# Two expert stages of an eight-stage network: scales and bias in two row groups, branch matmuls reordered, weight quantization and norms placed elsewhere

### Which function is being tuned?

```python
scores = softmax(xt @ gate_w.T)
weights, idx = top_k(scores, 2)
xs = xt[:, None, :] * weights[:, :, None]
for e in range(8):
    mask = (idx == e)
    h  = silu(xs @ w1[e].T + b1[e])
    x2 = h @ w2[e].T + b2[e]
    x3 = xs @ w3[e].T + b3[e]
    y  = y + sum(x2 * x3 * mask, axis=1)
z = silu(xt @ sw1.T) * (xt @ sw2.T) @ sw3.T
return y + z
```

### What was edited?

The bias rows (24 of them) move from rows 24 to 47 to rows 32 to 55, and the scale and bias matmuls each read only their own 24 rows instead of all 48. The scale of unit u + 2 is issued next to the bias of unit u, and the bias now opens the accumulation that w3 closes. The last term of a block's sum is added by TensorE in the output instead of by GpSimd (four more FP32 matmuls per block), with the shared expert's part first. The transpose of the routing gets bank 6, the second gate bank 7. The norms of a finished block are spread over several units, their transposes come later, and the weights are quantized in the first expert stage.

```diff
     def chosen(b):
-        made, bk = S["f_rowt"], b % 2
+        made, bk = S["f_rowt"], 6 if b else 0
@@ def scale(u)
-        pe.matmul(bank(M, bk), M.sel_e[:, e, :], M.f_ST[:, 512 * b:512 * b + 512], ...)
+        pe.matmul(bank(M, bk), M.sel_e[0:24, e, :], M.f_ST[0:24, 512 * b:512 * b + 512], ...)
+    def bias(u):
+        b, e = u // 8, u % 8
+        take(pe, M, 4)
+        if u == 0:
+            pe.wait_ge(S["f_bias"].sem, S["f_bias"].at())
+        pe.matmul(bank(M, 4), M.f_B3[32:56, e, :], M.f_ST[32:56, 512 * b:512 * b + 512], start=True, stop=False)
@@ def up(u)
-        pe.matmul(bank(M, 4), M.f_w3[:, e, :], M.f_XS[:, x, :], start=True, stop=False)
-        pe.matmul(bank(M, 4), M.f_B3[:, e, :], M.f_ST[:, 512 * b:512 * b + 512], start=False, stop=True)...
+    def gated(u):
+        e, made, x = u % 8, S["f_up"], u % 3
+        pe.matmul(bank(M, 4), M.f_w3[:, e, :], M.f_XS[:, x, :], start=False, stop=True)...
@@ def output(b)
-        pe.wait_ge(S["f_y"].sem, S["f_y"].at(n, 8 * b + 7))
         for j in range(4):
-            pe.matmul(o, M.f_G[:, i, 0, tk], M.f_sw3[:, 0, :], start=True, stop=False)
-            pe.matmul(o, M.f_G[:, i, 1, tk], M.f_sw3[:, 1, :], start=False, stop=False)
-            m = pe.matmul(o, M.f_Y[:, i, tk], M.ident[:, :], start=False, stop=True)
+            for c in range(2):
+                pe.matmul(o[j], M.f_G[:, i, c, tok[j]], M.f_sw3[:, c, :], start=(j == 0 and c == 0), stop=False, ...)
+        pe.wait_ge(S["f_y"].sem, S["f_y"].at(n, 8 * b + 6))
+        for j in range(4):
+            pe.matmul(o[j], M.f_Y[:, i, tok[j]], M.ident[:, :], start=False, stop=False, ...)
+        pe.wait_ge(S["f_tt"].sem, S["f_tt"].at(n, 8 * b + 7))
+        for j in range(4):
+            m = pe.matmul(o[j], M.f_TT[:, (8 * b + 7) % 3, tok[j]], M.ident[:, :], start=False, stop=True, ...)
@@ TensorE's loop
     for u in range(34):
         if u < 32:
             up(u)
+            if u < 30 and u % 8 != 6:
+                scale(u + 2)
+            bias(u)
+            gated(u)
+        if 1 <= u <= 32:
+            down(u - 1)
+        if u == 11:
+            turn_tensor(pe, S, M, n, 3, 7, M.XN, (S["normed"], (n, 3)))
         if u == 12:
-            turn_tensor(pe, S, M, n, 3, 7, M.XN, (S["normed"], (n, 3)))
-        if u == 15:
             gate(1, 12, 16)
         if u % 8 == 5 and u // 8 + 1 < 4:
             chosen(u // 8 + 1)
-        if u + 2 < 32:
+        if u < 30 and u % 8 == 6:
             scale(u + 2)
-        if 1 <= u <= 32:
-            down(u - 1)
@@
-        if u >= 13 and u % 8 == 5:
-            if n == 1:
-                turn_tensor(pe, S, M, 2, u // 8 - 1, 7, M.XN, ...)
-            else:
-                turn_tensor(pe, S, M, 4, u // 8 - 1, 7, M.XM, ...)
-        if n == 3 and u in (24, 25, 27):
-            quant_weights_tensor(pe, S, M, (24, 25, 27).index(u))
+        if n == 1 and u >= 14 and u % 8 == 6:
+            turn_tensor(pe, S, M, 2, u // 8 - 1, 7, M.XN, ...)
+        if n == 3 and u in (16, 24, 31):
+            b = (u - 9) // 8
+            turn_tensor(pe, S, M, 4, b, 7, M.XM, ...)
+        if n == 1 and u in (27, 28, 29):
+            quant_weights_tensor(pe, S, M, u - 27)
@@ VectorE's loop
-        if u % 8 < 4 and u // 8 + 1 < 4:
-            if u == 16:
-                gate(1, 12, 16)
-                share(1, 12, 16)
-            choose(u // 8 + 1, u % 8)
-        if u % 8 == 5 and u // 8 + 1 < 4:
-            stacked(u // 8 + 1)
+        b, e = u // 8, u % 8
+        if u == 16:
+            share(1, 12, 16)
+        if b < 3:
+            if e in (0, 1, 3, 4):
+                choose(b + 1, (0, 1, 3, 4).index(e))
+            elif e == 6:
+                stacked(b + 1)
         if u + 2 < 32:
             scale(u + 2)
+        if n == 3 and u in (17, 25):
+            turn_affine(dve, S, M, b - 2)
         if 1 <= u <= 32:
             down(u - 1)
+        if u == 13:
+            gate(1, 12, 16)
@@
-        if u >= 10 and u % 8 == 2:
-            leave(u // 8 - 1)
-        if u >= 12 and u % 8 == 4:
-            enter(u // 8 - 1)
-        if u >= 13 and u % 8 == 5 and n == 3:
-            turn_affine(dve, S, M, u // 8 - 1)
+        if u >= 8:
+            if e == 2:
+                leave(b - 1)
+            elif e == 3:
+                norm_mean(dve, S, M, n + 1, b - 1)
+            elif e == 4:
+                norm_refine(dve, S, M, n + 1, b - 1)
+            if e == (4 if again(u) else 5):
+                norm_scale(dve, S, M, n + 1, b - 1, M.X, M.XN)
+            elif e == (5 if again(u) else 6) and n == 3:
+                norm_front(dve, S, M, 5, b - 1, M.XN)
+            elif e == (6 if again(u) else 7) and n == 3:
+                norm_back(dve, S, M, 5, b - 1, M.XN, M.XM)
...
-        if n == 3 and u in (6, 7, 14, 15, 22, 23):
-            quant_weights_vector(dve, S, M, (6, 7, 14, 15, 22, 23).index(u))
+        if n == 3 and u == 32:
+            turn_affine(dve, S, M, 2)
+        if n == 1 and u in (2, 5, 7, 15, 23, 24):
+            quant_weights_vector(dve, S, M, (2, 5, 7, 15, 23, 24).index(u))
@@ GpSimd's loop
-        if u >= 10 and e == 2:
+        if b and e == 3:
             norm_root(pool, S, M, n + 1, b - 1)
-            if n == 3:
-                norm_root(pool, S, M, 5, b - 1)
+        if b and n == 3 and e == (5 if again(u) else 6):
+            norm_root(pool, S, M, 5, b - 1)
+        if e < 7:
...
```

More of the change, by code:

```diff
@@ L823, in expert_bias, with again @@
 def expert_bias(dve, S, M):
-    v, made, pm = S["vec"], S["f_bias"], M.part_e
-    hb, mb, r, r2, hi, mid = M.f_hb, M.f_mb, M.f_r, M.f_r2, M.f_hi, M.f_mid
+    v, made = S["vec"], S["f_bias"]
+    hb, mb, r, r2, hi, mid, b3, pm = (t[32:56, :] for t in (M.f_hb, M.f_mb, M.f_r, M.f_r2, M.f_hi, M.f_mid, M.f_b3, M.part_e))
     dve.wait_ge(S["in_zero"].sem, 48)
-    dve.tensor_copy(hb[:, :], M.f_b3[:, :]).then_inc(v.sem, v.tick())
+    dve.tensor_copy(hb, b3).then_inc(v.sem, v.tick())
     dve.wait_ge(v.sem, v.n)
-    dve.tensor_tensor(r[:, :], M.f_b3[:, :], hb[:, :], ALU.subtract).then_inc(v.sem, v.tick())
+    dve.tensor_tensor(r, b3, hb, ALU.subtract).then_inc(v.sem, v.tick())
     dve.wait_ge(v.sem, v.n)
-    dve.tensor_copy(mb[:, :], r[:, :]).then_inc(v.sem, v.tick())
+    dve.tensor_copy(mb, r).then_inc(v.sem, v.tick())
     dve.wait_ge(v.sem, v.n)
-    dve.tensor_tensor(r2[:, :], r[:, :], mb[:, :], ALU.subtract).then_inc(v.sem, v.tick())
-    dve.tensor_scalar(hi[:, :], hb[:, :], pm[:, 0:1], None, ALU.mult).then_inc(v.sem, v.tick())
+    dve.tensor_tensor(r2, r, mb, ALU.subtract).then_inc(v.sem, v.tick())
+    dve.tensor_scalar(hi, hb, pm[:, 0:1], None, ALU.mult).then_inc(v.sem, v.tick())
     dve.wait_ge(v.sem, v.n)
-    dve.scalar_tensor_tensor(mid[:, :], mb[:, :], pm[:, 1:2], hi[:, :], ALU.mult, ALU.add).then_inc(v.sem, v.tick())
+    dve.scalar_tensor_tensor(mid, mb, pm[:, 1:2], hi, ALU.mult, ALU.add).then_inc(v.sem, v.tick())
     dve.wait_ge(v.sem, v.n)
-    dve.scalar_tensor_tensor(r[:, :], r2[:, :], pm[:, 2:3], mid[:, :], ALU.mult, ALU.add).then_inc(v.sem, v.tick())
+    dve.scalar_tensor_tensor(r, r2, pm[:, 2:3], mid, ALU.mult, ALU.add).then_inc(v.sem, v.tick())
     dve.wait_ge(v.sem, v.n)
     for e in range(8):
-        dve.tensor_scalar(M.f_B3[:, e, :], r[:, :], pm[:, 3 + e:4 + e], None, ALU.mult).then_inc(made.sem, made.tick())
+        dve.tensor_scalar(M.f_B3[32:56, e, :], r, pm[:, 3 + e:4 + e], None, ALU.mult).then_inc(made.sem, made.tick())
     made.counts[()] = made.n
+def again(u):
+    return u >= 24
 def ffn_tensor(pe, S, M, n):
@@ L849, in gate @@
     def gate(part, a, z):
-        made = S["f_gate"]
-        take(pe, M, 0)
+        made, bk = S["f_gate"], 7 * part
+        take(pe, M, bk)
         for t in range(a, z):
@@ L854, in gate @@
                 pe.wait_ge(xnt.sem, xnt.at(n, t // 4))
-            m = pe.matmul(bank(M, 0, 8, 8 * t), M.XNT[:, 128 * t:128 * t + 128], M.f_gate[:, :], start=True, stop=True)
+            m = pe.matmul(bank(M, bk, 8, 8 * t), M.XNT[:, 128 * t:128 * t + 128], M.f_gate[:, :], start=True, stop=True)
         m.then_inc(made.sem, made.tick(n, part))
-        M.freed[0] = (S["f_shift"], (n, part))
+        M.freed[bk] = (S["f_shift"], (n, part))
     def shared(b, c, one, two):
@@ L873, in chosen @@
         for j in range(4):
-            pe.transpose(pt[0:48, 128 * j:128 * j + 128], M.f_PK[:, 4 * b + j, :, :].rearrange("p a h -> p (a h)"),
+            pe.transpose(pt[0:56, 128 * j:128 * j + 128], M.f_PK[:, 4 * b + j, :, :].rearrange("p a h -> p (a h)"),
                          M.identb[:, :]).then_inc(made.sem, made.tick(n, b))
@@ L882, in scale @@
             pe.wait_ge(S["f_st"].sem, S["f_st"].at(n, b))
-        pe.matmul(bank(M, bk), M.sel_e[:, e, :], M.f_ST[:, 512 * b:512 * b + 512], start=True, stop=True).then_inc(made.sem, made.tick(n, u))
+        pe.matmul(bank(M, bk), M.sel_e[0:24, e, :], M.f_ST[0:24, 512 * b:512 * b + 512], start=True, stop=True).then_inc(made.sem, made.tick(n, u))
```

(123 more changed lines are left out.)

6 lines of the change are left out of this document (2 added, 4 removed).

### Where does the old version spend its time?

One profiled execution on the slowest core, in us unless ns is written; L12 is line 12 of the kernel. 1 busy time (PEld: TensorE's weight loads), 2 busy tenths in 40 slices (PEclk: granted clock), 3 DMA queues, 4 the chain that ended last, 5 costly groups with the idle time before them and its releaser, 6 DMA issues.

```text
span 1213.9 us, 16784 instructions
## 1 busy us (share of the span) xinstructions
PE 1002.8 (83%) x6199; PEld 596.3 (49%) x6199; DVE 840.5 (69%) x1985; ACT 389.1 (32%) x638; POOL 350.0 (29%) x354
## 2 busy tenths in 40 slices
PE   8889899789998877699779766999998657988476
PEld 3434444324433655443334324776776435767254
DVE  6578887566554667766776498655955995688895
ACT  2435445333332343332323163121211222321121
POOL 5552222113233343212222341101020343242232
PEclk9899999889999687889899887899999886986777
DMA  5352222100000000000000000000000000000000
GB/s 130 102 160 61 60 55 78 61 31 1 1 0 1 1 1 1 1 1 1 1 0 1 0 1 3 1 1 1 1 1 1 0 1 1 2 2 2 0 10 26
DMA packets 11533, 24.33 MB, mean 20 GB/s; under 512 B 1323, under 2 KB 7635, under 8 KB 11315
## 3 DMA queue, kind: packets, MB, share of 16 engines
q1 hardware_dynamic: 11152, 22.28, 6.3%
q10 hardware_dynamic: 294, 0.91, 0.3%
HBM read 15.68 MB, written 7.34 MB: 19 GB/s over the span
## 4 chain that ended last, share of the span: by engine, by line
PE 58%; DVE 30%; issue 5%; ACT 3%; POOL 3%; DMA 1%; DVEq 0%; SPq 0%; ACTq 0%; POOLq 0%
PE ps L903 5%; PE ps L890 4%; PE ps L895 4%; PE ps L328 3%; PE ps L278 2%; PE ps L2198 2%; DVE a_MN L482 2%; DVE XN L131 2%; PE ps L2375 2%; PE ps L2217 2%; PE ps L1911 2%; PE ps L1865 2%; PE ps L1908 2%; PE ps L298 2%; PE ps L1197 1%
## 5 line engine op out<-in xcount | busy, mean ns | idle before, releaser
L1149 POOL TENSOR_TENSOR f_Y<-f_Y,f_TT 128x512 f32<-128x512 f32 x56 | 71.0, 1267 | 178.9 <-DVE f_TT L1037 178.9
L482 DVE TENSOR_REDUCE a_MN<-ps 128x1 f32<-128x384 f32 (+3 forms) x154 | 93.6, 638 | 29.5 <-PE ps L281 28.0
L105 POOL TENSOR_TENSOR rs<-t,mhalf 128x4 f32<-128x4 f32 x37 | 37.5, 1014 | 187.8 <-DVE t L94 187.5
L1114 ACT ACTIVATE f_HH<-ps,pack_zero 128x512 f32<-128x512 f32 x64 | 44.0, 687 | 135.2 <-PE ps L890 135.2
L162 DVE TENSOR_TENSOR X<-ps,X 128x512 f32<-128x512 f32 x32 | 22.0, 687 | 91.4 <-PE ps L1921 48.6
L903 PE MATMUL ps<-f_HH,pack_zero 128*128 128x512 f32 x128 | 74.6, 666 | 5.7 <-DVE f_TT L1037 5.7
L1028 DVE TENSOR_TENSOR f_XS<-ps,XNT 128x512 f32<-128x512 f32 x64 | 43.9, 689 | 48.4 <-PE ps L883 48.2
L622 ACT ACTIVATE a_PT<-ps 128x1024 f32<-128x1024 f32 x56 | 57.4, 1025 | 61.4 <-PE ps L298 61.3
L2198 PE MATMUL ps<-pack_one,XNT 128*128 128x352 f32 x128 | 52.5, 562 | 22.2 <-DVE q_HH L2247 22.0
L890 PE MATMUL ps<-f_XS,pack_zero 128*128 128x512 f32 x128 | 69.3, 624 | 1.1 <-DVE f_XS L1028 1.1
L1037 DVE SCALAR_TENSOR_TENSOR f_TT<-ps,pack_zero,f_X 128x512 f32<-128x512 f32 x64 | 47.9, 749 | 31.7 <-PE ps L903 31.7
(11 more groups left out here) (326 smaller groups left out, 2376.8 us busy)
## 6 DMA issues: line engine op xcount, KB each, us to landing
scratch<-a_parts SPq DMA_DIRECT2D x16, 384.0 KB, 3.8
a_QS<-scratch SPq DMA_DIRECT2D x14, 288.0 KB
a_KS<-scratch SPq DMA_DIRECT2D x42, 96.0 KB
pack_one<-in_one SPq DMA_DIRECT2D x1, 2679.5 KB, 9.1
pack_zero<-in_zero SPq DMA_DIRECT2D x3, 884.5 KB, 4.5
X<-in_x SPq DMA_DIRECT2D x4, 256.0 KB, 10.4
out_x<-X SPq DMA_DIRECT2D x4, 256.0 KB, 2.1
a_QS<-a_MT SPq DMA_DIRECT2D x42, 4.0 KB
```

The lines of the kernel that those rows point to most:

```text
L482: dve.tensor_reduce(M.a_MN[:, n % 2, ti, h0:h0 + k], bank(M, M.bank["a_max", n, jj], 128 * (ti + 1) * k).rearrange("p (a c) -> p a c", a=k ...
L1149: pool.tensor_tensor(M.f_Y[:, i, :], M.f_Y[:, i, :], M.f_TT[:, u % 3, :], ALU.add).then_inc(made.sem, made.tick(n, u))
```

### How long did it take before?

| what | value |
|---|---|
| time, median of 3 runs | 1213.12 us (1211.0 to 1213.93) |
| profiled execution, own time / span | 1215.62 us / 1213.9 us |
| TensorE, VectorE, ScalarE, GpSimd busy in the span | 83%, 69%, 32%, 29% |
| first expert stage: first w1 matmul to last residual | 250.2 to 397.9 us |
| second expert stage: the same | 530.8 to 697.2 us |
| VectorE busy with the weights' quantization, all in the second expert stage | 16.9 us |
| mean granted TensorE clock, as a share of full | 0.879 |

### What was predicted before the run?

Both expert stages were taken as bound by TensorE's program order, with losses where it waits between units. Terms 18 + 4 + 11 + 8 + 2 - 5 - 3 = 35 us, taken as 31, gave 1182 us, 8 in 10 between 1170 and 1195.

### Did it help?

Run time went down by 2.8%.

The changed kernel takes 1176.91 us (median of 4 runs, 1175.12 to 1182.91) beside 1212.09 us for the kernel before on the same chip: 35.2 us less, ratio 0.9717 with a 95% interval of 0.9679 to 0.9755 (the 35.2 us are between the medians, the ratio is of the means). The forecast was 1182 us, 1170 to 1195.

A forecast was written before the change was run, and what follows sets the result against it.

The forecast's parts named there:

- About 18 us of TensorE's waits in the second stage, and 4 us of matmuls at a lower clock, would go.: Second expert stage: spreading norms over units and later transposes remove about 18 of 20 us of waits, plus 4 us slow matmuls.
- The waits came from GpSimd, which stood behind its second root while the block's sum waited.: Second expert stage: waits for twice-normalized blocks, 9.9 us, come from GpSimd's order, with a 5.06 us gap in the chain.
- Matmuls in separate row groups run at the same time, 52 pairs, 11 us.: Both expert stages: the 0.21 us scale matmul runs beside the bias in another row group; 26 pairs per stage give 11 us.
- The tails give back 8 us for two stages, and four more matmul pairs in six other outputs cost 5 us.: Stage ends: GpSimd's 1.27 us addition and eight of twelve small matmul pairs leave the tail; extra pairs elsewhere cost 5 us.
- The first stage takes the weights' 16.9 us of VectorE work almost for free, 3 us.: First expert stage: slack nearly hides 16.9 us of VectorE weight work, 3 us allowed; about 2 us of routing waits go.
- the strongest way to the other side: First stage: weight parts up to 3.3 us delay scaled tokens, clock halves, row groups overlap nothing; near 1220 us; slower 0.03.
- The sum.: Both expert stages together: 18 + 4 + 11 + 8 + 2 - 5 - 3 = 35 us gained, taken as 31.

### Why was the prediction right, and which steps of it were wrong?

The forecast was 1182 us, between 1170 and 1195; the changed kernel took 1176.9 us, 35.2 us less than the 1212.1 us of the kernel before on the same chip.

The main cause, which the runs show, is where the two norms of a finished block stand in the second expert stage. Before, VectorE did both in one unit. In its strict order the stacked routing and the next scaled tokens stood behind 7.5 us of norms, and TensorE stood still three times, 4.7 and 5.2 us in front of its transposes and 6.3 us in front of its scale matmul: 16.2 of its 25.3 us of idle time. With the norms, roots and transposes alone put back into their old places, the three stops came back as 16.0 us, the second expert stage went from 136.1 to 156.4 us, and the kernel took 1196.0 us, 19.6 us below the kernel before instead of 35.2. The transposes were not moved alone, so what their later place gives by itself is not shown.

Second is the overlap of the scale and bias matmuls, 9.0 us over both stages. The weights' quantization, with it alone put back, lengthened the second stage by 12.2 us and shortened the first by 9.6 us, so only the 2.6 us between them are gained by its move. Norms and weights both put back made the second stage 167.5 us, about as long as before (167.1).

Point by point:

- **About 18 us of TensorE's waits in the second stage, and 4 us of matmuls at a lower clock, would go.** This was right in size: its idle time fell from 25.3 to 4.0 us, and the granted clock over the stage rose from 0.93 to 1.00 of 2.4 GHz. What the clock alone was worth was not measured. The prediction gave a cause only for the waits for the twice-normalized blocks; in the trace the longest wait for the stacked routing (6.3 us) is another of the three stops behind the norms, and the 2.6 us for the second gate stood behind a part of the weights' quantization.
- **The waits came from GpSimd, which stood behind its second root while the block's sum waited. This step was wrong.** In the kernel before, with the second root moved behind one more addition, GpSimd took the sum's term in the middle of the old gap. TensorE's waits stayed at 10.0 and 6.9 us, the stage at 167.2 us, and the time did not fall (ratio 1.0028, 1.0001 to 1.0055). GpSimd was waiting for VectorE's variance, 5.10 us. The gap in the chain of waits was labelled only "issue" on GpSimd's side, and the prediction took the engine at which the chain passed for the one that held it up.
- **Matmuls in separate row groups run at the same time, 52 pairs, 11 us.** This was right and a little large. In the changed kernel the scale and bias start at the same 588.13 us and a unit takes 3.1 us instead of 3.3. With both matmuls reading all 56 rows, the bias starts 0.23 us behind the scale, and the two stages are 9.0 us longer. The count was off by two: the changed loop pairs them in 27 of the 32 units of a stage, 54 in all. The attention stage of the kernel before was a sound guide: there four matmuls of 32 rows each started together at 24.47 us. The Trainium skill, "TensorE: Matmul & The Clock Gate", section "Why this matters for your kernels", says that matmuls with few rows, placed in distinct row groups, run concurrently, and that one with 32 rows takes as long as one with 128. This case's traces agree as far as they go: the pair starts together, and 24 and 56 rows both took 0.38 to 0.39 us.
- **The tails give back 8 us for two stages, and four more matmul pairs in six other outputs cost 5 us.** With the old output put back, the tail from the last w2 to the residual was 6.8 us in the second stage instead of 3.5, and 3.3 us longer in the first stage too: 6.6 us where 8 were forecast. The stages were only 1.6 and 0.6 us longer, which leaves 4.4 us for the extra pairs where 5 were forecast. Part of the tail was the clock: behind the wait for GpSimd's addition, seven of the twelve pairs at the end of the second stage took 0.43 us or more instead of 0.22. The kernel took 1178.0 us, 33.4 us below the kernel before against 35.2, so the net of the whole piece is about 2 us and, by the total times, not told from zero.
- **The first stage takes the weights' 16.9 us of VectorE work almost for free, 3 us. This term was sized wrong.** It cost 9.6 us: without the weights the first stage takes 131.9 us, with a TensorE clock of 1.00 instead of 0.97. VectorE is idle for 37% of that stage without them, but a weight part of several operations in a row, up to 3.5 us, makes the joined product late, and TensorE waits for it (4.2 us in four waits instead of 0.9 in one), at a lower mean clock over the stage. This is a mild form of what the prediction named as the strongest way to the other side: there the scaled tokens were to be held back, here it was the joined products.
- **The sum.** For the second stage the terms give 18 + 4 + 5.5 + 4 - 2.5 = 29 us, and 31.0 were measured. For the first they give 5.5 + 4 + 2 - 2.5 - 3 = 6 us, and 6.9 were measured. That the first came out is luck: the 6.6 us too little for the weights are made up by something that the sum did not have. One part can be read: 3.0 us of waits for joined products in the kernel before, which are 0.9 once the weights are out of the stage. The second came out near because the waits were read from the rows, whatever caused them; as a theory of the cause the prediction was half wrong.

What stays open: the pieces do not add up stage by stage. In the second stage norms, weights, overlap and output, each put back alone, are worth 20.3 + 12.2 + 4.7 + 1.6 = 38.8 us, and the stage gained 31.0. With norms and weights both back, it is no shorter than before although scale and bias still overlap in it. TensorE then waits 7.8 us for joined products in front of w2, which was 2.7 us in the kernel before, so the new order seems to bear late products less well; no run put the order of w2 back. In the first stage the overlap and the output give 4.3 + 0.6 us and the weights take 9.6, yet the stage gained 6.9. The other 11.6 us come from what no run put back: the order within the units, the places of that stage's routing and norms, and the banks given to the routing and the second gate. Single profiled executions scatter too: the first stage took 145.2 us in the kernel before with the later root, where its code is that of the kernel before (148.4), so its 6.9 us may be 3.7.

### What carries over to other kernels?

A helper engine in strict order should do side work in pieces no longer than its slack per unit; here two norms in one unit (7.5 us in units of 3.3) cost more than all the quantization work did, and weight parts of up to 3.5 us still cost 9.6 us. Before blaming the engine at which a chain passes a gap, look at what that engine itself was waiting for, in the timeline. And work moved from one loaded loop to another is paid there too: put it back alone and read both stages before calling it hidden.

### What did the runs show of the hardware?

The attention stage between the two expert stages has the same code in all eight kernels, but not the same time. From the last residual before it to the first w1 matmul behind it, it took 132.1 to 132.5 us at a mean granted clock of 0.77 in four of them (the kernel before, the changed one, and those with the later root and the old output), 133.7 us at 0.76 with the norms back, and 134.3 to 134.5 us at 0.73 in three (weights back, both back, shared row groups). The clock of the expert stage ahead of it does not settle which: it was 1.00 in two of the three longest cases but 0.98 with the row groups shared, and also 0.98 with the later root, whose attention stage got 0.77. The traces don't show the cause, but these 2 us must be counted when stages are compared one by one.
